# A twin buffer for the second copies of routed rows, weights carried in the rows, and twelve tiles normalised before a stage

### What does this kernel compute?

```
h = layernorm(x)
logits = h @ router_w.T + experts_bias
values, chosen = top_k(logits, 2)            # per token
weight = softmax(values)                     # two weights per token
routed(e, h) = (silu(h @ w1[e]) * (h @ w3[e])) @ w2[e]
shared(h)    = (silu(h @ sw1) * (h @ sw3)) @ sw2
x = x + shared(h) + sum_k weight[k] * routed(chosen[k], h)
```

### What was edited?

The second choice of each token is sent from a twin of the row buffer. SyncE copies the 128 features of two tiles at a time into the twin by a transfer within the chip's own memory; GpSimd writes the second target column there. The twins of the first four quads lie in a buffer that is used for something else before (results of the third experts) and after (staged weights), the others in a new one. ScalarE computes the two weights of each token quad by quad and writes them into a spare column (129) of the row and of its twin, so that a result can be scaled where it is copied out of PSUM; the scaling after the last load is gone. In the third experts, the first three units (12 tiles) are normalised in the last step of the attention before.

```diff
@@ Dispatch.send: rows to their slots, quad g, choice k
-    def send(self, core, pool, g, k, after):
+    def send(self, core, pool, twin, g, k):
-        pool.wait_ge(self.slotted, g + 1)
-        if k == 1:
-            for t in range(QUAD):
-                pool.wait_ge(self.sent[t], after * DMA_INC)
-            nc.gpsimd.tensor_copy(self.xhat[:, tiles, P].bitcast(U32), core.w["route_dest"][:, 1, tiles]).then_inc(self.bumped, 1)
+        if k == 0:
+            nc.gpsimd.tensor_copy(twin[g][:, :, P].bitcast(U32), core.w["route_dest"][:, 1, tiles]).then_inc(self.bumped, 1)
+            pool.wait_ge(self.slotted, g + 1)
+            pool.wait_ge(self.weighed, g + 1)
+        else:
             pool.wait_ge(self.bumped, g + 2)
+            pool.wait_ge(self.twinned[g], 2 * DMA_INC)
         for t in range(QUAD):
             at = QUAD * g + t
             nc.gpsimd.indirect_dma_start(
-                core.rows, bass.IndirectOffsetOnAxis(ap=self.slot[:, k, at:at + 1], axis=0), self.xhat[:, at], None
-            ).then_inc(self.sent[t], DMA_INC)
+                core.rows, bass.IndirectOffsetOnAxis(ap=self.slot[:, k, at:at + 1], axis=0), twin[g][:, t] if k else self.xhat[:, at], None
+            ).then_inc((self.sent_early if g < EARLY_QUADS else self.sent)[t], DMA_INC)
@@ SyncE, last experts
+                def twin_rows(u):
+                    if u == 0:
+                        sp.wait_ge(back_both, EARLY_BACK)
+                    sp.wait_ge(row_ready, u + 1)
+                    sp.dma_start(twin[u // 2][:, u % 2 * 2:u % 2 * 2 + 2, 0:P], pair(d.xhat, u)[:, :, 0:P]).then_inc(d.twinned[u // 2], DMA_INC)
                 for u in range(DUOS):
                     ...
+                    if u >= 8:
+                        twin_rows(u - 8)
+                for u in range(DUOS - 8, DUOS):
+                    twin_rows(u)
@@ GpSimd, after the steps
-                d.send(core, pool, 4, 1, 9)
-                d.send(core, pool, 5, 0, None)
-                d.send(core, pool, 5, 1, 11)
-                d.send(core, pool, 6, 0, None)
-                d.send(core, pool, 7, 0, None)
-                d.send(core, pool, 6, 1, 14)
-                d.send(core, pool, 7, 1, 14)
+                d.send(core, pool, twin, 4, 1)
+                for g in range(5, QUADS):
+                    for k in range(2):
+                        d.send(core, pool, twin, g, k)
@@ VectorE, a routed block's result
-                        ins = nc.vector.tensor_copy(y_rows[b % GATHERS][:], y)
+                        ins = nc.vector.tensor_scalar(y_rows[b % GATHERS][:], y, x_rows[b % LOADS][:, P + 1:P + 2], None, ALU.mult)
@@ VectorE, the end
-                dve.wait_ge(leaned, 1)
-                nc.vector.tensor_scalar(weight[:, 0], lean[:], -0.5, 0.5, ALU.mult, ALU.add)
-                nc.vector.tensor_scalar(weight[:, 1], lean[:], 0.5, 0.5, ALU.mult, ALU.add).then_inc(weighted, 1)
-                dve.wait_ge(weighted, 1)
                 for u in range(UNITS):
                     part = slice(u * UNIT, (u + 1) * UNIT)
-                    dve.wait_ge(rows_scaled, u + 1)
-                    for t in range(UNIT):
-                        at = u * UNIT + t
-                        ins = nc.vector.scalar_tensor_tensor(core.x[:, at], y_in[:, 0, at], weight[:, 0, at:at + 1], core.x[:, at],
-                                                             ALU.mult, ALU.add)
-                    ins.then_inc(half_summed, 1)
+                    dve.wait_ge(y_landed[u], 2 * DMA_INC)
+                    nc.vector.tensor_tensor(core.x[:, part], core.x[:, part], y_in[:, 0, part], ALU.add).then_inc(half_summed, 1)
                     dve.wait_ge(half_summed, u + 1)
                     nc.vector.tensor_tensor(core.x[:, part], core.x[:, part], y_in[:, 1, part], ALU.add).then_inc(summed, 1)
@@ ScalarE: weigh(0) to weigh(4) in steps 10, 12, ... 18, weigh(5) to weigh(7) after the steps
+                def weigh(g):
+                    tiles = slice(QUAD * g, QUAD * g + QUAD)
+                    act.wait_ge(chosen_made, g + 1)
+                    ...
+                    nc.scalar.activation(d.lean[:, tiles], d.apart[:, tiles], ACT.Tanh, scale=0.5).then_inc(d.leaned, 1)
+                    act.wait_ge(d.leaned, g + 1)
+                    nc.scalar.activation(twin[g][:, :, P + 1], d.lean[:, tiles], ACT.Copy, bias=0.5, scale=0.5)
+                    nc.scalar.activation(d.xhat[:, tiles, P + 1], d.lean[:, tiles], ACT.Copy, bias=0.5, scale=-0.5).then_inc(d.weighed, 1)
@@ ScalarE, the end
-                nc.scalar.activation(lean[:], d.apart[:], ACT.Tanh, scale=0.5).then_inc(leaned, 1)
-                act.wait_ge(weighted, 1)
-                for u in range(UNITS):
-                    act.wait_ge(y_landed[u], 2 * DMA_INC)
-                    for t in range(UNIT):
-                        at = u * UNIT + t
-                        ins = nc.scalar.activation(y_in[:, 1, at], y_in[:, 1, at], ACT.Copy, scale=weight[:, 1, at:at + 1])
-                    ins.then_inc(rows_scaled, 1)
@@ narrow_attention, VectorE, in front of the last duo's outputs
+                    if not over_keys and step == DUOS + LAG - 1 and place == 0:
+                        for u in range(EARLY_UNITS):
+                            unit_normed(core, core.early_xhat[u], u)
@@ sparse_experts, VectorE
-                to_end = norm_links(core, dve, SECOND_HALF)
-                for u in range(UNITS):
+                for u in range(EARLY_UNITS, UNITS):
                     if u == UNITS // 2:
-                        some_links(to_end, NORM_LINKS)
+                        norm_scale(core, dve, SECOND_HALF)
                     ...
-                    for t in range(UNIT):
-                        at = u * UNIT + t
-                        ins = nc.vector.tensor_scalar(xhat[u % 4][:, t], core.x[:, at], core.mean[:, at:at + 1],
-                                                      core.rstd[:, at:at + 1], ALU.subtract, ALU.mult)
-                        if u < UNITS // 2:
-                            some_links(to_end, 1)
-                    ins.then_inc(xhat_ready, 1)
+                    unit_normed(core, xhat[u % 4], u).then_inc(xhat_ready, 1)
```

More of the change, by code:

```diff
@@ L1644, with unit_normed @@
 ACT_TILES = 5
+EARLY_UNITS = 3
+def unit_normed(core, out, u):
+    for t in range(UNIT):
+        at = u * UNIT + t
+        ins = core.nc.vector.tensor_scalar(out[:, t], core.x[:, at], core.mean[:, at:at + 1], core.rstd[:, at:at + 1],
+                                           ALU.subtract, ALU.mult)
+    return ins
 def sparse_experts(core, name, out=None):
@@ L1663, in sparse_experts @@
         shift = sb("shift", [P, TILES])
-        xhat = [sb(f"xhat{n}", [P, UNIT, P]) for n in range(4)]
+        xhat = core.early_xhat
         logits_t = [sb(f"logits_t{n}", [P, P]) for n in range(2)]
@@ L1738, in _ @@
                 for u in range(UNITS):
-                    sp.wait_ge(xhat_ready, u + 1)
+                    if u >= EARLY_UNITS:
+                        sp.wait_ge(xhat_ready, u - EARLY_UNITS + 1)
                     sp.dma_start(by_token(rows)[:, u * UNIT:(u + 1) * UNIT], xhat[u % 4][:]).then_inc(rows_stored[u % 4], DMA_INC)
@@ L1964, in _ @@
                     if u < UNITS:
-                        pe.wait_ge(xhat_ready, u + 1)
+                        if u >= EARLY_UNITS:
+                            pe.wait_ge(xhat_ready, u - EARLY_UNITS + 1)
                         if u >= 2:
@@ L2057, in __init__ @@
         self.slot = sb("slot", [P, 2, TILES], U32)
-        self.apart = sb("apart", [P, TILES])
+        self.apart, self.lean = (sb(n, [P, TILES]) for n in ("apart", "lean"))
+        self.leaned, self.weighed = (core.sem("moe3_" + n) for n in ("leaned", "weighed"))
         self.shift = sb("dispatch_shift", [P, TILES])
@@ L2061, in __init__ @@
         self.sent = [core.sem(f"moe3_sent{n}") for n in range(QUAD)]
+        self.sent_early = [core.sem(f"moe3_sent_early{n}") for n in range(QUAD)]
         self.bumped = core.sem("moe3_bumped")
-    def send(self, core, pool, g, k, after):
+        self.twinned = [core.sem(f"moe3_twinned{n}") for n in range(QUADS)]
+    def send(self, core, pool, twin, g, k):
         nc = core.nc
         tiles = slice(QUAD * g, QUAD * g + QUAD)
-        pool.wait_ge(self.slotted, g + 1)
-        if k == 1:
-            for t in range(QUAD):
-                pool.wait_ge(self.sent[t], after * DMA_INC)
-            nc.gpsimd.tensor_copy(self.xhat[:, tiles, P].bitcast(U32), core.w["route_dest"][:, 1, tiles]).then_inc(self.bumped, 1)
+        if k == 0:
[3 more added lines that the diff above has]
+        else:
             pool.wait_ge(self.bumped, g + 2)
+            pool.wait_ge(self.twinned[g], 2 * DMA_INC)
         for t in range(QUAD):
@@ L2076, in send @@
             nc.gpsimd.indirect_dma_start(
-                core.rows, bass.IndirectOffsetOnAxis(ap=self.slot[:, k, at:at + 1], axis=0), self.xhat[:, at], None
-            ).then_inc(self.sent[t], DMA_INC)
```

(60 more changed lines are left out.)

### What did one profiled run look like?

The page is one execution under the profiler, slowest core; times in us unless marked ns, Lnnn a source line. Parts: engine busy times, 40 slices in busy tenths (PEclk is TensorE's granted clock), DMA queues, the critical chain, the costliest instruction groups (busy, mean ns, idle before and its releaser), DMA issues. The chain is left out here.

```text
span 1464.1 us, 43536 instructions
## 1 busy us (share of the span) xinstructions
PE 1275.0 (87%) x17143; PEld 1089.9 (74%) x17143; DVE 994.3 (68%) x2539; ACT 889.1 (61%) x2064; POOL 591.3 (40%) x575
## 2 busy tenths in 40 slices
PE   7999999989999998999248996599976789988994
PEld 5888999976888896788225554399964678878994
DVE  7798898764443422999777787855547899763446
ACT  5666666643444453999736662476635678626884
POOL 4343333330000001334246662276627875563662
PEclk9999999999999999999669998799997999998997
DMA  6511110019997000332000001022222111112335
GB/s 208 195 33 29 38 28 2 3 45 165 165 158 78 1 1 15 102 113 64 1 15 20 20 10 60 11 78 71 70 58 60 42 42 43 36 48 72 94 86 190
DMA packets 148824, 94.13 MB, mean 64 GB/s; under 512 B 56240, under 2 KB 136624, under 8 KB 148112
## 3 DMA queue, kind: packets, MB, share of 16 engines
q1 hardware_dynamic: 139984, 73.51, 23.5%
q0 software_dynamic: 8640, 17.84, 4.0%
HBM read 51.32 MB, written 39.99 MB: 62 GB/s over the span
## 5 line engine op out<-in xcount | busy, mean ns | idle before, releaser
L1756 POOL DMA_INDIRECT moe_x_rows<-moe_rows,moe_source x71 | 85.7, 1208 | 84.7 <-DVE moe_source L1848 50.0
L439 POOL TENSOR_TENSOR wide_probs<-wide_probs,wide_key_mask 128x512 f32<-128x512 f32 x44 | 64.5, 1486 | 116.1 <-ACT wide_probs L623 116.1
L919 POOL TENSOR_TENSOR attn_col_bd<-attn_col_t,group_mask_sb 128x1024 f32<-128x1024 f32 x32 | 60.6, 1894 | 106.6 <-ACT attn_row_t L1150 106.6
L889 POOL MEMSET attn_v_bd<- 128x576 f32 x2 | 1.2, 614 | 250.9 <-POOLq L168 250.9
L2516 DVE TENSOR_TENSOR moe_hidden<-banks,moe_gate 128x256 f32<-128x256 f32 x103 | 43.1, 424 | 83.5 <-ACT moe_gate L2721 82.2
L2288 POOL DMA_INDIRECT moe_results<-moe_y_rows,moe_until_blocks x71 | 68.7, 968 | 50.5 <-issue 29.7
L3341 ACT ACTIVATE moe_router<-banks,moe_rb_sb 128x512 f32<-128x512 f32 x64 | 41.4, 689 | 63.1 <-PE banks L3474 45.5
L2227 POOL DMA_INDIRECT moe_until_blocks<-moe_results,moe_slot x64 | 60.7, 949 | 43.4 <-POOLq L168 25.4
L2076 POOL DMA_INDIRECT moe_rows<-moe_xhat,moe_slot x64 | 62.2, 973 | 37.6 <-DVE moe_slot L2436 18.6
L2946 PE MATMUL banks<-moe_xb_t,moe_until_blocks 128*128 128x128 f32 x568 | 75.0, 275 | 0.0
L2946 PEld LDWEIGHTS banks<-moe_xb_t,moe_until_blocks 128*128 128x128 f32 x568 | 69.0, 192 | 0.0
(11 more groups left out here) (466 smaller groups left out, 4305.6 us busy)
## 6 DMA issues: line engine op xcount, KB each, us to landing
moe_rows<-route_empty_sb SPq DMA_DIRECT2D x8, 2624.0 KB, 23.5
attn_ctx<-in_ctx_t SPq DMA_DIRECT2D x48, 128.0 KB, 2.1
moe_until_blocks<-moe_rows SPq DMA_DIRECT2D x71, 66.0 KB, 1.9
moe_pack_sb<-in_moe_pack SPq DMA_DIRECT2D x8, 578.0 KB, 4.2
moe_results<-moe_y_rows SPq DMA_DIRECT2D x71, 64.0 KB, 1.5
moe_w_sb<-in_moe_w SPq DMA_DIRECT2D x2, 2048.0 KB, 7.2
moe_until_back<-moe_results SPq DMA_DIRECT2D x16, 256.0 KB, 5.9
moe_pack_sb<-in_moe_pack SPq DMA_DIRECT2D x9, 384.0 KB, 4.8
```

The lines of the kernel that those rows point to most:

```text
L439: nc.gpsimd.tensor_tensor(some, some, keys, ALU.mult).then_inc(masked, 1)
L919: nc.gpsimd.tensor_tensor(col_bd[:], col_t[u.parity][:].unsqueeze(1).to_broadcast(shape), w["group_mask"][:].unsqueeze(2).to_broadcast(sha ...
L1756: nc.gpsimd.indirect_dma_start(x_rows[b % GATHERS][:], None, rows, bass.IndirectOffsetOnAxis(ap=source[:, b:b + 1], axis=0)).then_inc(gath ...
```

### What were the times without the change?

| | before |
|---|---|
| median of 3 runs | 1467.19 us (1466.43 to 1474.45) |
| profiled execution, its own time | 1466.32 us |
| its span in the profile | 1464.1 us |
| TensorE busy | 1275.0 us, 87% |
| VectorE busy | 994.3 us, 68% |
| ScalarE busy | 889.1 us, 61% |
| GpSimd busy | 591.3 us, 40% |
| third experts begin | about 896 us |
| last attention begins to send rows | in the steps up to 1273 us |
| first routed block in TensorE | 1324.76 us |
| last result scattered | 1438.59 us and after |

### Did it help?

New time over old: 0.9931, so faster.

The changed kernel takes 1459.68 us (median of 6 runs, 1457.98 to 1460.14) where the kernel before, timed beside it, takes 1468.15 us: 8.5 us or 0.58% less by the medians. The ratio of the compared runs is 0.9931, with a 95% interval of 0.9917 to 0.9946, so the gain is between 0.54 and 0.83%. The profiled execution took 1457.98 us, the shortest of the six.

What follows compares the result with a forecast made beforehand. GpSimd's sends were taken as the chain from 1273.89, VectorE's sums as setting the end. Net 3.8 (sends less loop cost) + 1 (clock) + 3.8 (tail) + 1.5 (early tiles) = 10.1 us off 1467.19: 1457 us, range 1452.5 to 1461.5.

Steps and rivals of the forecast that it cites:

- the sends: GpSimd's 32 indirect sends: the twin removes the stops before second sends, worth about 5 us, which reaches idle TensorE.
- The cost in the attention loop: ScalarE in the attention loop: one Tanh and two small copies, with a wait, per weighing step cost 1.2 us.
- The rival: Attention loop: Tanh and Exp share no table, five weighings cost 13 us, end near 1470 us; no separate chance given.
- The low clock: TensorE after its wait for routed rows: a shorter idle stretch may spare some matmuls at low clock, 1 us.
- The early tiles: Start of the third experts: 12 tiles normalised beforehand let TensorE start at once, later half needs statistics; 1.5 us.
- the tail: Sums after the last loads: six units of two 0.69 us adds end at 1457.6 instead of 1461.42, 3.8 us.

### Why was the prediction right, and which term was too large?

The prediction was 1457 us, between 1452.5 and 1461.5 us; 1459.68 us was measured, 8.5 us less than before, where the sum had promised 10.1 us: about 5 us from the sends less 1.2 us for new work in the attention loop, 1 us from the clock, 3.8 us at the end and 1.5 us from the tiles normalised early.

**The main cause is the removed stop between the two sends of a row.** Before, GpSimd had to wait for a quad's first sends to have read the rows before it could rewrite the target column and send again; in the last four quads it stood still for that three times, for 1.5 to 1.6 us. With a twin buffer, 32 sends take 40.11 us where they took 45.44 us. With the stops alone put back in the changed kernel they take 45.96 us, and the kernel takes 1466.82 us (0.9968 of the kernel before, in place of 0.9931). TensorE idled 8.70 us for the first routed rows and now idles 3.53 us, so the gain reaches it, and the stretch through the routed blocks is 110.50 to 110.58 us in all six traces: nothing is given back there. The prediction had 5 us for this, and 5.33 us came.

**The cost in the attention loop was put too high.** I took 1.2 us off for the Tanh and the two copies that ScalarE now does in five of the steps. At a granted clock of 0.95 the loop's later steps took 63.53 us before and 63.65 us in the changed kernel with the weighing put back to the end. With the weighing in the loop they took 64.03 us in the changed kernel, 64.20 us with the stops put back and 64.02 us with the early tiles undone: about 0.5 us more. This holds only between traces at one clock: the changed kernel with the second of the two adds of each unit at the end left out ran these steps at 0.97 and took 62.46 us, with the weighing in. A weighing takes 0.46 us from the start of the Tanh to the start of the next instruction. Five of them are 2.3 us, so most of it seems to fall into time in which ScalarE would have waited; that is inferred from the sum and not shown. The timeline of ScalarE after:

```profile
1238.02 0.48 ACT L2785 ACTIVATE attn_row_t<-banks,attn_bq_sb 128x256 f32<-128x256 f32 x1
1238.37 0.22 ACT L2729 ACTIVATE moe_lean<-moe_apart 128x4 f32<-128x4 f32 x1
1238.63 0.21 ACT L2731 ACTIVATE moe_until_blocks<-moe_lean 128x4 f32<-128x4 f32 x1
1238.74 0.19 ACT L2732 ACTIVATE moe_xhat<-moe_lean 128x4 f32<-128x4 f32 x1
1238.83 0.86 ACT L2795 ACTIVATE attn_xhat<-x,attn_shift,rstd 128x128 f32<-128x128 f32 x2
...
1273.37 1.28 ACT L2753 ACT_TABLE_LOAD   x1
```

**The rival did not happen.** It had two loads of ScalarE's function tables per weighing, if Tanh did not share a table with Exp, and an end near 1470 us. Between 1150 and 1300 us, where all eight weighings lie, the trace after has one table load, at 1273.37, for the Silu that follows the attention, as the trace before had at 1273.15; no Tanh has one. Both traces have four loads in all. The Trainium skill's page "ScalarE: Activation LUTs", section "Table sets: the hidden batching unit", says that Exp and then Tanh need one load because they lie in the same set; the trace agrees.

**The low clock was sized right.** I gave 1 us for matmuls that a shorter idle stretch would spare. From the first routed transpose to the first routed rows in the hidden layer it took 5.70 us at a granted clock of 0.51 and now takes 4.70 us at 0.64. With the stops alone put back it was 5.33 us at 0.55, so 0.64 us of the 1.00 us is shown to hang on the stops; the rest is as large as the spread of this stretch, which took 4.37 us at 0.68 in the kernel with the weighing at the end, after much the same idle time as the changed one. The two windows, before and after (from:to, us, busy us and instructions of TensorE, its weight loads, VectorE, ScalarE and GpSimd, then the granted clock, the DMA engines' share and GB/s):

```profile
1324.76:1330.46 5.70, 5.70 (x28) 5.70 (x28) 1.01 (x3) 1.38 (x5) 0.00 (x0) 0.51 0.26 64
```

```profile
1319.56:1324.26 4.70, 4.70 (x28) 4.70 (x29) 0.72 (x2) 1.27 (x4) 0.00 (x0) 0.64 0.28 63
```

**The early tiles were right in size, for another reason.** 1.5 us was predicted; the stretch from the last reciprocal of the attention before to the logits went from 20.67 to 19.20 us, and with the early tiles alone undone in the changed kernel it was 20.67 us again. The forecast had TensorE start at once, with the statistics of the later half taking back the rest of its 3.93 us of idle time. The trace after shows neither. TensorE still idles 2.13 us, until its own sequencer has passed the barrier between the two stages (line 168 of the kernel), and from there to the logits no row of it waits for VectorE. Counted from the reciprocal it starts after 7.50 us in place of 9.00 us, and that is the whole gain. That the size came out was luck.

**The term that was too large is the tail: 3.8 us was promised and about 2 us came.** The step had VectorE's last add end 3.8 us earlier and let the end of the kernel follow it. The last add did come 3.97 us earlier after the first load, but the end did not follow: it went from 2.68 us after the last add to 4.87 us after it. What the adds no longer set, the transfers do, 4 MB of loads and 2 MB of stores that now run into each other: a store took 3.6 us in the median from issue to landing before, and 5.6 us after. The other kernels agree: a store took 6.0 to 6.3 us where the weighing is early, and 3.9 us with the weighing alone put back to the end. Around VectorE's last add, which ended at 1461.42 us before and at 1451.33 us after, the DMA engines' share was 0.54 before and is 1.14 after (windows of 4 us, before and after, the share being the last number but one):

```profile
1458.00:1462.00 4.00, 0.00 (x0) 0.00 (x0) 3.35 (x10) 0.00 (x0) 0.00 (x0) 0.50 0.54 158
```

```profile
1450.00:1454.00 4.00, 0.00 (x0) 0.00 (x0) 1.29 (x2) 0.00 (x0) 0.00 (x0) 0.50 1.14 343
```

Whether a store waits there for the DMA engines or behind the loads in SyncE's queue, no run separates.

That the last add came out so close was luck too. The step read "the results are all loaded by 1440.96 + 8.39 = 1449.35". That row is the time in which SyncE's queue issues its 16 loads; they land later: the last was issued at 1448.9 us and loads took 5.9 us in the median to land. In the trace after, VectorE began its third unit of four tiles 8.43 us after the first load, nearly the 8.39 us of that row, but because the second unit had landed at 1441.90 and was added first. From there it took 1.33 us per unit, hardly more than the 1.29 us in which one unit lands when the second add is left out.

Windows of the end, from the first load to the end of the span, of before, after and a kernel that is the changed one with the second of the two adds of each unit left out:

```profile
1440.96:1464.10 23.14, 1.84 (x15) 1.49 (x13) 15.78 (x47) 10.58 (x34) 0.00 (x0) 0.62 0.84 272
```

```profile
1434.84:1456.20 21.36, 1.76 (x14) 1.41 (x12) 11.95 (x21) 0.16 (x1) 0.00 (x0) 0.61 0.89 295
```

```profile
1436.77:1457.80 21.03, 1.77 (x14) 1.42 (x12) 6.94 (x13) 0.17 (x1) 0.00 (x0) 0.61 0.92 299
```

VectorE's busy time falls from 15.78 to 11.95 to 6.94 us, the stretch from 23.14 to 21.36 to 21.03 us: with far fewer adds the end hardly moves, since VectorE then waits for each unit's load. Over the three traces that weigh early and keep both adds the end takes 21.36, 20.55 and 20.93 us, over the two that weigh at the end 23.14 and 22.92 us: 2.1 us between the means.

The stretches of the two traces add up: -1.47 (early tiles), +0.80 (to the sends, of which 0.50 in the attention's later steps), -5.33 (sends), -1.08 (to the first routed rows in the hidden layer), +0.08 (routed blocks), -1.78 (end), and +0.88 that the trace after was later before any changed instruction ran: -7.9 us, which is 1464.1 to 1456.2. The terms that the forecast named came to 5.33 - 0.50 + 1.08 + 1.47 + 1.78 = 9.2 us of its 10.1 us: the tail was 2.0 us too large, and the loop's cost, 0.7 us too high, hid a part of that. The other 1.3 us lie in stretches that it did not name and that differ by more than this from trace to trace. What stays open is what the weights in the rows are worth alone: by stretches about 2 us at the end less 0.5 us in the loop, but in whole times the kernel with the weighing at the end could not be told from the changed one (0.9930 and 0.9931, a difference known to 4.4 us).

### What carries over to other kernels?

Where one engine sends a buffer twice with a field rewritten in between, a second copy made by another queue takes the wait for the first read off that engine; it pays in full only as long as something idles at the far end for the last send, as TensorE did for 8.70 us. A queue's row in the timeline is its issuing time: add the time to landing before calling data loaded. When an engine at the end of a kernel is made faster, look at the share of the DMA engines there first: here it was 0.84 over the whole end, so the next limit was already near, and about half of the gain was lost to it. And a time is to be compared only with one at the same granted clock: the same steps took 64.0 us at 0.95 and 62.5 us at 0.97.

### What did the runs show of the hardware?

- Loads and stores at the end shared the DMA engines at 392 GB/s over 4 us (from 1442 to 1446 us of the trace after), with the engines' busy share given as 1.03; the whole end ran at 295 GB/s. The Trainium skill's page "DMA: Bandwidth & Descriptors", section "Where 436 GB/s comes from", gives about 358 GB/s per core as the HBM limit that binds transfers between HBM and the on-chip memory, and 435 GB/s for the fabric, and says that a measured 425 GB/s is near the fabric's rate. The trace has a stretch above the lowest of these figures; here the measurement decides. No run here shows what a second core at work would leave.
- The granted clock after an idle stretch of TensorE was the lower, by and large, the longer the stretch: over the work that followed, up to the first routed rows in the hidden layer, it was 0.51 after 8.70 us of idle time, 0.55 after 9.11 us, 0.57 after 5.21 us, and 0.64 to 0.68 after 3.4 to 3.5 us, so even after the short stretch part of the work ran at the lower of the clock's two levels (1.2 in place of 2.4 GHz).
- The stretch between the attention's last steps and the sends has two lengths: about 11.2 us at a granted clock of 0.85 in four traces, 9.69 us at 1.00 in two, whatever the edit. Such a difference of 1.6 us is larger than two of the four terms of the forecast (1 and 1.5 us), and the one of up to 5.8 us in the code ahead of the change is larger than each of them.
